# Attention queries of sorted graph edges: four indirect gathers a chunk, or one-hot products against a q' table in SBUF

**Profiler page.** The page is one execution under the profiler, slowest core; times in us unless marked ns, Lnnn a source line. Parts: engine busy times, 40 slices in busy tenths (PEclk is TensorE's granted clock), DMA queues, the critical chain, the costliest instruction groups (busy, mean ns, idle before and its releaser), DMA issues.

```text
span 3925.6 us, 65107 instructions
## 1 busy us (share of the span) xinstructions
PE 2485.3 (63%) x13359; PEld 1832.5 (47%) x13359; DVE 2371.8 (60%) x6228; ACT 1098.5 (28%) x2332; POOL 2265.5 (58%) x1849
## 2 busy tenths in 40 slices
PE   3667766766667666666666666630366664776774
PEld 2445555555555555555554555520366554332322
DVE  5677777777777777777777777747755556020103
ACT  0344444344444344444444444420000001010100
POOL 2688888888888888888888888810155552000000
PEclk7797888788888888888888888865588888888887
DMA  3333333333333333333333333330133332323331
GB/s 68 68 80 79 79 79 80 82 77 80 80 80 79 80 80 79 79 80 79 80 76 82 79 79 79 77 53 10 46 128 128 128 128 102 106 100 115 100 115 47
DMA packets 539294, 328.45 MB, mean 84 GB/s; under 512 B 344724, under 2 KB 465672, under 8 KB 539168
## 3 DMA queue, kind: packets, MB, share of 16 engines
q1 hardware_dynamic: 368936, 166.12, 16.8%
q0 software_dynamic: 103232, 80.71, 9.4%
q10 hardware_dynamic: 67080, 80.97, 6.2%
HBM read 218.53 MB, written 107.30 MB: 83 GB/s over the span
## 4 chain that ended last, share of the span: by engine, by line
POOL 34%; DMA 24%; issue 19%; PE 10%; DVE 7%; another core or an unknown queue 2%; ACT 1%; ACTq 1%; SPq 1%; POOLq 1%; DVEq 0%
POOL qg L448 18%; POOL xg L441 15%; DMA bufR<-v_table 10%; PE bank L854 6%; DMA bufA<-adj 5%; DMA qg<-q_table,idx_slot 5%; DMA alpha_em<-adj 3%; DMA xg<-in_x_dram,idx_slot 2%; POOL bufA L468 1%; SPq L291 1%; DVE bufR L1170 1%; DVE bufR L1172 1%; DVE bufR L1146 1%; DVE bufR L1145 1%
## 5 line engine op out<-in xcount | busy, mean ns | idle before, releaser
L441 POOL DMA_INDIRECT xg<-in_x_dram,idx_slot x800 | 984.7, 1231 | 307.3 <-issue 233.2
L448 POOL DMA_INDIRECT qg<-q_table,idx_slot x800 | 1004.0, 1255 | 243.9 <-issue 243.6
L1045 DVE TENSOR_SCALAR bufR<-iota_pair,pairA 125x500 bf16<-125x500 f16 x1600 | 689.1, 431 | 0.0
L749 PE MATMUL bank<-W2c,bufA 128*125 128x192 f32 x1600 | 482.6, 389 | 321.9 <-DVE alpha_em L1038 321.7
L760 PE MATMUL bank<-bufR 125*125 125x500 bf16 x1600 | 518.3, 461 | 107.4 <-ACT bufR L506 54.2
L468 POOL TENSOR_TENSOR bufA<-bufR,alpha_em 125x544 f32<-125x544 f32 x224 | 260.9, 1183 | 454.1 <-issue 356.9
L749 PEld LDWEIGHTS bank<-W2c,bufA 128*125 128x125 f32 x1600 | 289.4, 224 | 408.5 <-issue 254.6
L1036 DVE TENSOR_TENSOR kt<-kt,qg 125x256 f32<-125x256 f32 x200 | 85.5, 427 | 559.0 <-DMA qg<-q_table,idx_slot 558.3
L1044 DVE TENSOR_SCALAR bufR<-iota_p,loA 125x125 bf16<-125x125 bf16 x1600 | 422.2, 264 | 0.0
L751 PE MATMUL bank<-Wlv,bufA 128*125 128x128 f32 x1600 | 410.6, 344 | 0.0
L816 PE MATMUL bank<-bufA 125*125 125x136 f32 x1792 | 301.5, 332 | 170.1 <-POOL bufA L468 152.3
(11 more groups left out here) (215 smaller groups left out, 3376.9 us busy)
## 6 DMA issues: line engine op xcount, KB each, us to landing
v_table<-bufA SPq DMA_DIRECT2D x200, 265.6 KB
adj<-bufR ACTq DMA_DIRECT2D x402, 122.1 KB
bufR<-v_table SPq DMA_DIRECT2D x112, 265.6 KB
bufR<-v_table ACTq DMA_DIRECT2D x112, 265.6 KB
alpha_em<-adj SPq DMA_DIRECT2D x9, 3051.8 KB
bufA<-adj SPq DMA_DIRECT2D x9, 3051.8 KB
xg<-in_x_dram,idx_slot POOLq DMA_INDIRECT x800
qg<-q_table,idx_slot POOLq DMA_INDIRECT x800, 3.0
```

Source lines behind the costliest of these rows:

```text
L441: pool.indirect_dma_start(xg[:, q * G + j, :], None, x, bass.IndirectOffsetOnAxis(ap=idx_slot[:, q, j:j + 1], axis=0)).then_inc(s_x_rows[q ...
L448: pool.indirect_dma_start(qg[:, q * G + j, :], None, q_table, bass.IndirectOffsetOnAxis(ap=idx_slot[:, q, G + j:G + j + 1], axis=0)).then_ ...
L749: pe.matmul(pair_bank(j // 2)[:, j % 2, 0:DK + D], lhsT=hidT[:, q, e], rhs=W2c[:, :], start=True, stop=True)
L1045: m = dve.tensor_scalar(ohp[:, k, j, :], iota_pair[0:P, :], pairA[:, bass.ds(n, 1), j], None, ALU.is_equal)
```

**Starting point.**

| | us |
|---|---|
| median of 3 runs (lowest to highest) | 3919.65 (3918.36 to 3919.98) |
| span of the profiled execution | 3925.6 |
| GpSimd busy, whole span | 2265.5 (58%) |
| VectorE busy, whole span | 2371.8 (60%) |
| TensorE busy, whole span | 2485.3 (63%) |
| ScalarE busy, whole span | 1098.5 (28%) |

**Task.**

```python
q = (node_attr @ Wq).reshape(n, H, 8)
x_src = node_attr[src]
k = (x_src * (edge_sh @ Wang_k.T) @ Wlin_k * (relu(edge_attr @ W1k + b1k) @ W2k)).reshape(e, H, 8)
v = (x_src * (edge_sh @ Wang_v.T) @ Wlin_v * (relu(edge_attr @ W1v + b1v) @ W2v)).reshape(e, H, 16)
alpha = einsum('ehq,qk,ehk->eh', q[dst], Wdot, k)
amax = segment_max(alpha, dst); ealpha = exp(alpha - amax[dst])
out = segment_sum(ealpha / segment_sum(ealpha, dst)[dst] * v, dst) @ Wout
# then layernorm(x + out), three layers of sum aggregation with an MLP, layernorm
```

**Change tried.** The q' table stays in SBUF (`q_sb`), and the indirect gathers of it are gone. Alpha is computed by steps over pairs of chunk and destination block, 224 in all: step s broadcasts the chunk's destinations relative to the block over all partitions (`dl`, bf16, from a small DRAM table), compares them with the partition number (`one_hot`), multiplies the transposed one-hot by the block's 125 rows of q' (`q_edges`, four matmuls into bank 0), multiplies by the chunk's k, reduces, and adds to alpha, which begins at zero. The k of the last 27 chunks is kept in a ring. The first 200 steps run inside the loop over chunks, one step in each chunk; the other 24 run behind it.

```diff
+    RING = 27
...
-        q_table = dram("q_table", (N, DK))
+        local_dst = dram("local_dst", (SB, GE), BF16)
...
-        qg = sb("qg", [P, 2 * G, DK])
+        q_sb = sb("q_sb", [P, NB, DK])
...
-        vo = bufA[0:P, 3000:3000 + 2 * G * W].rearrange("p (q j f) -> p q j f", q=2, j=G)
+        vo = bufP[0:P, 2 * 1280:2 * (1280 + 2 * G * W)].bitcast(F32).rearrange("p (q j f) -> p q j f", q=2, j=G)
+        kt = bufA[0:P, 3000:3000 + RING * G * DK].rearrange("p (r j k) -> p r j k", r=RING, j=G)
+        dl = bufR[:, 6500:7000].bitcast(BF16).rearrange("p (s e) -> p s e", s=2)
+        ohT = bufR[0:P, 7000:8000].rearrange("p (s e) -> p s e", s=2)
...
-            sp.wait_ge(s_qnc, len(range(0, NB, 8)))
-            sp.dma_start(q_table.rearrange("(b p) k -> p b k", p=P),
-                         qn[:, :].rearrange("p (b k) -> p b k", b=NB)).then_inc(s_qst, 16)
-
+            sp.wait_ge(s_dl_rows, 1)
+            sp.dma_start(local_dst.rearrange("(k q) e -> q k e", k=SK), dl_rows).then_inc(s_dl_st, 16)
+            sp.wait_ge(s_dl_st, 16)
...
+            def load_dl(i, q):
+                sp.dma_start(dl[:, q, :], one(dl_v, i)[0, q].partition_broadcast(128)).then_inc(s_dl[q], 16)
...
+                    sp.wait_ge(s_ohT, done(2 * i + q))
+                    sp.sem_inc(s_pad, 1)
+                    load_dl(i + 1, q)
                     store(i, q)
...
+            with sp.Fori(IT, SB // 2 - 1) as i:
+                for q in range(2):
+                    sp.wait_ge(s_ohT, done(2 * i + q))
+                    sp.sem_inc(s_pad, 1)
+                    load_dl(i + 1, q)
 
             sp.wait_ge(s_halo, 1)
-            sp.wait_ge(s_alpha, 2 * IT + 2)
+            sp.wait_ge(s_alpha, SB)
...
-            def gather_q(q, g):
-                pool.wait_ge(s_idx_q, g + 1)
-                pool.sem_inc(s_pad, 1)
-                for j in range(G):
-                    pool.indirect_dma_start(qg[:, q * G + j, :], None, q_table,
-                                            bass.IndirectOffsetOnAxis(ap=idx_slot[:, q, G + j:G + j + 1], axis=0)).then_inc(s_q_rows[q], 16)
...
                     gather_x(q, 2 * i + q + 2)
-                    gather_q(q, 2 * i + q)
-            for q in range(2):
-                gather_q(q, NC - 2 + q)
...
             def rads(g, q):
                 act.wait_ge(s_edges, done(g))
-                act.wait_ge(s_alpha, two_ago(g))
+                act.wait_ge(s_values, two_ago(g))
...
                 pe.wait_ge(s_xTc, one_ago(g))
                 if not first:
                     pe.wait_ge(s_taken, 2 * g - 2)
+                if not isinstance(g, int) or g >= 3:
+                    pe.wait_ge(s_qk, g - 2)
...
             def edges(q, g):
                 pe.wait_ge(s_gated, done(g))
                 pe.wait_ge(s_hidc, done(g))
-                pe.wait_ge(s_alpha, one_ago(g))
+                pe.wait_ge(s_values, one_ago(g))
...
+            def q_edges(s, k):
+                b = pe.value_load(walkB[0:1, 1, bass.ds(s, 1)], min_val=0, max_val=NB - 1)
+                pe.wait_ge(s_ohT, done(s))
+                pe.sem_inc(s_pad, 1)
+                for j in range(G):
+                    mm = pe.matmul(bank[0][0:P, j * DK:(j + 1) * DK], lhsT=ohT[:, k, j:GE:G],
+                                   rhs=q_sb[:, bass.ds(b, 1), :].rearrange("p o k -> p (o k)"), start=True, stop=True)
+                mm.then_inc(s_q_edges, 1)
...
             def slot(i, q):
                 g = 2 * i + q
+                first = isinstance(g, int) and g == 0
                 if within(g + 1):
                     features(1 - q, g + 1)
+                if not first:
+                    pe.wait_ge(s_xTc, done(g + 1) if within(g + 1) else done(NC - 1))
+                    pe.wait_ge(s_taken, 2 * g + 2)
+                    q_edges(g - 1, 1 - q)
                 edges(q, g)
...
+            pe.wait_ge(s_taken, SA + 2)
+            pe.wait_ge(s_qk, NC - 1)
+            q_edges(NC - 1, 1)
+            with pe.Fori(IT, SB // 2) as i:
+                for q in range(2):
+                    pe.wait_ge(s_qk, 2 * i + q)
+                    q_edges(2 * i + q, q)
...
-                dve.tensor_copy(qn[:, g * DK:(g + m) * DK], bank[4][0:P, 0:m * DK]).then_inc(s_qnc, 1)
+                dve.tensor_copy(q_sb[:, g:g + m, :].rearrange("p b k -> p (b k)"), bank[4][0:P, 0:m * DK]).then_inc(s_qnc, 1)
...
+            link(dve.tensor_scalar(dl_rows, dstRB, -1.0, float(P), ALU.max, ALU.min))
+            dve.sem_inc(s_dl_rows, 1)
...
             def finish(i, q, g):
                 dve.wait_ge(s_radc, done(g))
+                slot_of = g % RING
                 for b in range(2):
-                    r = dve.tensor_tensor(kt[:, q, 2 * b:2 * b + 2, :], rad[:, q, 2 * b:2 * b + 2, 0:DK],
-                                          pair_bank(b)[:, :, DK + D:], ALU.mult)
-                r.then_inc(s_k, 1)
+                    home = kt[:, bass.ds(slot_of, 1), 2 * b:2 * b + 2, :].rearrange("p o j k -> p (o j) k")
+                    dve.tensor_tensor(home, rad[:, q, 2 * b:2 * b + 2, 0:DK], pair_bank(b)[:, :, DK + D:], ALU.mult).then_inc(s_k, 1)
                 dve.wait_ge(s_vfree, g + 1)
                 dve.tensor_tensor(vo[:, q, :, :].rearrange("p j (h v) -> p j h v", h=H)[:, :, :, 0:D // H],
                                   rad[:, q, :, DK:].rearrange("p j (h v) -> p j h v", h=H),
                                   bank[6][0:P, :].rearrange("p (j h v) -> p j h v", j=G, h=H), ALU.mult).then_inc(s_values, 1)
-                dve.wait_ge(s_q_rows[q], 16 * G * i + 16 * G)
-                dve.wait_ge(s_k, g + 1)
-                dve.tensor_tensor(kt[:, q, :, :], kt[:, q, :, :], qg[:, q * G:(q + 1) * G, :], ALU.mult).then_inc(s_qk, 1)
-                dve.wait_ge(s_qk, g + 1)
-                dve.reduce_sum(alpha_em[:, bass.ds(g * (G * H), G * H)],
-                               kt[:, q, :, :].rearrange("p j (h k) -> p (j h) k", h=H), axis=AX_X).then_inc(s_alpha, 1)
+
+            def one_hot(i, q, s):
+                dve.wait_ge(s_dl[q], 16 * i + 16)
+                dve.wait_ge(s_q_edges, two_ago(s))
+                dve.tensor_scalar(ohT[:, q, :], dl[0:P, q, :], iota_col[0:P, :], None, ALU.is_equal).then_inc(s_ohT, 1)
+
+            def alpha(s, keys_made=None):
+                c = dve.value_load(walkB[0:1, 0, bass.ds(s, 1)], min_val=0, max_val=NC - 1)
+                dve.wait_ge(s_q_edges, done(s))
+                dve.wait_ge(s_k, keys_made or 2 * s + 2)
+                dve.tensor_tensor(qk[:, :, :], kt[:, bass.ds(c % RING, 1), :, :].rearrange("p o j k -> p (o j) k"),
+                                  bank[0][0:P, 0:G * DK].rearrange("p (j k) -> p j k", j=G), ALU.mult).then_inc(s_qk, 1)
+                dve.wait_ge(s_qk, s + 1)
+                dve.reduce_sum(part_alpha[:, :], qk[:, :, :].rearrange("p j (h k) -> p (j h) k", h=H), axis=AX_X).then_inc(s_reduced, 1)
+                dve.wait_ge(s_reduced, s + 1)
+                if not isinstance(s, int) or s >= 1:
+                    dve.wait_ge(s_alpha, s)
+                o = alpha_em[:, bass.ds(c * (G * H), G * H)]
+                dve.tensor_tensor(o, o, part_alpha[:, :], ALU.add).then_inc(s_alpha, 1)
...
+            dve.wait_ge(s_wst, 16 * TERMS)
+            link(dve.memset(alpha_em[:, :], 0.0))
...
                 if within(g + 1):
                     gated(1 - q, g + 1)
+                if not first:
+                    alpha(g - 1)
                 if within(g + 3):
                     rest1(1 - q, g + 3)
                 mark(2 * g, 0)
                 mark(2 * g + 1, 1)
                 if within(g + 3):
                     part3(1 - q, g + 3)
+                one_hot(i, q, g)
                 finish(i, q, g)
 
             for q in range(2):
...
+            alpha(NC - 1)
+            with dve.Fori(IT, SB // 2) as i:
+                for q in range(2):
+                    one_hot(i, q, 2 * i + q)
+                    alpha(2 * i + q, 2 * NC)
```

More of the change, by code:

```diff
@@ L132, in gnn @@
         idx_src = sb("idx_src", [P, NC * G], I32)
-        idx_dst = sb("idx_dst", [P, NC * G], I32)
-        idx_slot = sb("idx_slot", [P, 2, 2 * G], I32)
+        idx_slot = sb("idx_slot", [P, 2, G], I32)
         es = sb("es", [P, 2, G, 2, A])
         xg = sb("xg", [P, 2 * G, D])
-        qg = sb("qg", [P, 2 * G, DK])
+        q_sb = sb("q_sb", [P, NB, DK])
+        iota_col_i = sb("iota_col_i", [128, 1], I32)
+        iota_col = sb("iota_col", [128, 1])
+        qk = sb("qk", [P, G, DK])
+        part_alpha = sb("part_alpha", [P, G * H])
         rad = sb("rad", [P, 2, G, DK + D])
-        kt = sb("kt", [P, 2, G, DK])
         alpha_em = sb("alpha_em", [P, T * H])
@@ L176, in gnn @@
         v_ring = bufR[0:P, 0:NV * G * W].rearrange("p (u e) -> p u e", u=NV)
-        qn = bufR[0:P, 2 * N:2 * N + NB * DK]
         acc = bufP[0:P, 0:2 * NB * W].bitcast(F32).rearrange("p (b w) -> p b w", b=NB)
@@ L201, in gnn @@
         junk = alpha_em[0:QA, 2400:2400 + NC]
```

(58 more changed lines are left out.)

**Estimate beforehand.** With GpSimd off the path, VectorE and a loop through TensorE were taken to bound the kernel at 10.8 us a chunk. Sum: 3920 - 310 saved + 98 behind the loop + 14 at the start = 3722 us, between 3625 and 3840.

**After the run.**

| | before | after |
|---|---|---|
| median (lowest to highest), us | 3919.82 (3918.36 to 3926.66) | 4392.04 (4388.43 to 4399.97) |
| span of the profiled execution, us | 3925.6 | 4386.6 |
| mean granted TensorE clock over the span | 0.817 | 0.81 |

What follows compares the result with a forecast made beforehand.

Steps and rivals of the forecast that it cites:

- one new register load: On VectorE in each chunk of the loop: a register load of 0.29 us, from 63.9 us of issue over 224 steps.
- What is gone: GpSimd in the chunk loop: four gathers left of eight, about 6.2 us a chunk instead of 12.35, so off the path.
- the bound: VectorE in the chunk loop, next after GpSimd: 9.3 us with waits, 10.4 us with the new work in each chunk.
- The loop through TensorE: Chunk loop, TensorE with VectorE through bank 0: take, q' products, edge products, turning, copies, odd count; 10.2 to 11.5 us.
- A chunk was forecast at 10.8 us: Chunk loop, VectorE and the TensorE loop together: 10.8 us a chunk, 200 times 1.55 or 310 us saved.
- the size of the q' products: TensorE, each chunk: four q' products at 4 times 0.28 us, with start about 1.4 us.
- about 4 us for the edge products: TensorE, each chunk: edge products of about 4 us inside the loop that closes through bank 0.
- What was given back: Outside the chunk loop: 98 us for the steps behind it and about 14 us at the start, 112 in all.
- The 24 steps behind the loop: After the chunk loop, serial over VectorE and TensorE: about 4.1 us each, 98 us added.
- The start: Before the chunk loop: clearing of alpha and a table stored before the first loads, about 14 us added.
- The other side: TensorE loop at a low clock, products waiting for the take: 11.9 us a chunk, about 3945 us; chance of slower 0.07.

**Why the prediction was wrong.**

**The main cause was left out of the sum.** The prediction counted one new register load, VectorE's, at 0.29 us, and none on TensorE. The change has TensorE load the block number from SBUF in every chunk, behind its wait for the odd take (the step of VectorE that empties bank 0) and ahead of the q' products. In the loop that load takes 1.94 us. In a chunk of the timeline the take ends at 1505.14 us and the products begin 2.78 us later, and all the work that closes the loop stands behind them: edge products, turning (the transposes of the next chunk), ScalarE's copies, the odd count, the next take. With that load alone removed (block 0 for every step, wrong rows but equal work) the kernel took 3832.6 us instead of 4392.0. That is 559 us, more than the whole loss of 472, and it puts the kernel just inside the forecast range of 3625 to 3840. With both loads kept but issued before the waits it took 3893.3 us, 0.7% faster than before the change.

**The price was read from a place with other conditions.** The 0.29 us came from the loop of 224 summing steps, where nothing is stored from SBUF. It is right there and in the steps behind the chunk loop (0.30 us). In the chunk loop the load meets the store of v, 266 KB a chunk, which SyncE issues 2.1 us before it (1503.22 against 1505.3). With the store issued behind the products instead, and SyncE's later loads with it, the register load in the same place took 0.46 us. The page "SBUF — State Buffer" of the Trainium skill opens with the statement that SBUF's engine ports and DMA ports can't contend with each other. The register load of an engine is not free of DMA traffic here: it took 1.94 us with the store in its old place and 0.46 us with the store later.

**The trace of the kernel before showed such slow loads.** ScalarE loads a register in that same chunk loop, and its slow cases stand in the view of its line:

```profile
L534 ACTq TENSOR_LOAD <-goal x162: 448/461/1756, 1000.8 to 1999.8; - x162
```

Sorted by the DMA packets of the trace, the 63 of these loads that meet packets of the v store take 1.15 us at the median and the 99 others 0.46. In the changed kernel it is 1.65 us for the 71 that meet them and 0.46 for the 71 others.

**What is gone was right.** GpSimd with four gathers a chunk leaves the path: its gathers then follow 1872 us of idle time. VectorE is not the bound either. It is busy 632 of 1000 us in the loop, against 725 before.

**The loop through TensorE was named, and mis-sized.** A chunk was forecast at 10.8 us, 10.2 to 11.5 by the clock. It took 14.1; without TensorE's load 11.3, inside that span. So the structure was right, and the missing load is the step that failed. The 0.5 us between 10.8 and 11.3 make up 100 of the 111 us by which the kernel without that load stays above the forecast of 3722. A smaller error is the size of the q' products: 1.4 us came from the mean of 278 ns for one matmul record of the k product, but a float32 product has two records, and those of k had 304.5 us in 200 chunks, 1.52 us for four. The q' products took 2.0 to 2.1 us at either clock (2.09 at half, 2.04 at full clock), beside weight loads of 323 ns each where those of the k product had 227 in the kernel before.

**The granted clock adds to it, in a way that no term had.** The prediction took about 4 us for the edge products of a chunk. That is what they had in the kernel before (4.1 us); behind the longer wait they run at half clock for longer. Per chunk, between 1000 and 2000 us (edge products from the first start to the last end, from the traces):

| | changed kernel | without TensorE's load | v store later |
|---|---|---|---|
| us a chunk | 14.1 | 11.3 | 13.7 |
| idle before the q' products, us | 3.0 | 1.0 | 1.5 |
| edge products, us | 5.1 | 4.1 | 6.1 |
| granted clock during them | 0.64 | 0.83 | 0.52 |

So of the 2.8 us a chunk that the missing load gives, about 2 are the shorter wait and about 1 is the clock. Issuing the v store later gives 1.5 us of the wait and loses 1.0 again to the clock, which leaves 94 us of the whole time (4392.0 to 4298.5). The page "TensorE: Matmul & The Clock Gate" of the Trainium skill, section "Part 1: The HAM clock gate", lists two states that one will see for this gate, half and full clock. The traces here show these two and no other, and the two lengths of the same matmul (0.52 and 0.33 us for a pair of the k product) agree in direction.

**What was given back.** The 24 steps behind the loop were forecast at 98 us and took about 115, at a clock of 0.52. The start was forecast at 14 us more, and was 4 us shorter at the first take.

**The other side was named at too low a price.** The prediction's way to a slower kernel was this same loop at 11.9 us a chunk and 3945 us, with a chance of 0.07. It lacked the load too, so it stopped 447 us short.

**What to carry to other kernels.**

A register that is loaded from SBUF inside a loop is an instruction in the engine's order: put it ahead of the waits, where the engine is idle anyway, and never between a semaphore and the work that closes the loop. Busy time hides it; look at the queue instructions of its line, and at "issue" before the first instruction that uses the register. Take its price from a stretch with the same transfers: the slow cases of another engine's register load in the same loop are such a price, and the median hides them. When a wait becomes shorter, look at the clock before counting it as gained.

**What the runs showed of the hardware.**

- A register load from SBUF took 0.30 us on TensorE and VectorE with no store from SBUF under way, and 1.94 us on TensorE and 1.89 on VectorE shortly behind the issue of a store of 266 KB. With that store moved it took 0.46 us, beside the adjacency store of 122 KB. ScalarE's register load took 1.65 us at the median beside packets of the large store and 0.46 without them.
- Four q' products of float32, whose weights are the one-hot read at every fourth column, took 2.0 to 2.1 us at half and at full clock. Their weight loads took 323 ns at either, those of the k product 227 ns in the kernel before and 333 in the kernel with the late store, at clocks of 0.85 and 0.75 in the loop.
- Less waiting did not mean a higher clock. With 3.0 us idle before the q' products the loop had a granted clock of 0.84, with 1.5 us idle (v store late) 0.75, with 1.0 us idle (no load on TensorE) 0.91. TensorE was busy for 737, 837 and 839 of 1000 us in these three. With the v store late the half clock covers nearly all of the edge products of every chunk (0.52 in them), in the changed kernel about seven tenths (0.64). The rows show no cause for the order.
